# Second attention and the last feed-forward layer in one block

### Which function is being tuned?

```python
x = _layernorm(x + _L0_attn_ref(x, ...))          # full attention, 16 heads
x = _layernorm(x + _L0_ffn_ref(x, ...))           # two local-attention layers with GELU feed-forward
x = _layernorm(x + _L1_attn_ref(x, ...))
x = _layernorm(x + _L1_ffn_ref(x, ...))
# _L1_attn_ref: normalise, project to q, k, v (16 heads of 8), rotary, then
t = 1.0 + qk + 0.5 * qk * qk                      # a Taylor softmax, so keys can be summed into forms first
attn = t / jnp.sum(t, axis=-1, keepdims=True)     # and queries read the sums; @ v, @ w_o
# _L1_ffn_ref: hidden 384, integer weights times 1/127
h = jax.nn.silu(x @ wg.T) * (x @ wu.T)
return h @ wd.T
```

### What was edited?

The separate feed-forward phase is gone; its queues are appended to those of the attention block. Attention's last step (chunks 6 and 7) is written out by hand, with the weight transposes and the first two feed-forward chunks between its operations. The feed-forward tiles reuse tiles and banks of the attention: G lies in CQ, SQ, QR; U0 and U1 in CK and SK; chunk 0 takes other banks than the rest. For chunk 7 all gate and value pairs stand ahead of the down projection of chunk 6, and its own down projection, sum, normalisation and store are in halves of two tiles each. Instead of the closing of the semaphores with barriers, they are released.

```diff
-def phase_ffn(nc, s, start, ended, kept, weights, c, gate, hidden, ln, norm_out, by_act, x_out_d=None, arrived=None, landing=None, following=None):
...
-def phase_l1_attention(nc, s, kept, start, following, ended):
+def phase_l1(nc, s, kept, start, ffn, ended, x_out_d, landing):
...
+        wide = [t[:, :, :, :].rearrange("p u t d -> p u (t d)") for t in (CK, SK)]
+        G, U, FY = (CQ, SQ, QR), (wide[0], wide[1], s.sb("U2", [P, 2, CH])), s.sb("FY", [P, 2, CT, D])
...
+        def pieces(n):
+
+            return [slice(0, CT // 2), slice(CT // 2, CT)] if n == CHUNKS - 1 else [slice(0, CT)]
+
+        def hidden_banks(n, k):
+
+            return ((pF[0], pF[1]), (pK, pV), (pM[0], pM[1]))[k if n else k % 2]
+
+        def turned_in(n):
+
+            return (pV, pZ)[n] if n < 2 else pT
...
+            @block.sync
+            def _(sp):
+                for n in range(CHUNKS):
+                    for i, tiles in enumerate(pieces(n)):
+                        sp.wait_ge(ffn.done, n + i + 1)
+                        sp.dma_start(FfnFeed.rows(x_out_d, n)[:, tiles], X[:, n, tiles]).then_inc(landing.sems[n % 2], 16)
+                sp.wait_ge(landing.sems[0], 16 * CHUNKS // 2)
+                sp.wait_ge(landing.sems[1], 16 * (CHUNKS // 2 + 1))
...
                     step(b)
+
+                def power(n):
+                    reach(pool, ffn.done, n - 1)
+                    for i, tiles in enumerate(pieces(n)):
+                        pool.wait_ge(ffn.var_out, n + i + 1)
+                        nc.gpsimd.tensor_tensor(frstd[:, n % 2, tiles], fveps[:, n % 2, tiles], mhalf[:, tiles], ALU.pow).then_inc(ffn.rstd_out, 1)
+
+                at(power_out, 5)
+                at(power_out, 6)
+                power(0)
+                at(power_out, 7)
                 ended.release()
+                for n in range(1, CHUNKS):
+                    power(n)
...
+                for b in range(-2, B - 1):
                     step(b)
-                pe.wait_ge(ft_ready, PH * CHUNKS)
-                pe.wait_ge(k_spun, CHUNKS)
-                following.turn_weights(pe, (pF[0], pF[1], pK))
-                pe.wait_ge(v_taken, CHUNKS)
-                pe.wait_ge(done, 1)
-                following.turn(pe, pV, ident)
+
+                def turn_weights():
+                    pe.wait_ge(ft_ready, PH * CHUNKS)
+                    pe.wait_ge(k_spun, CHUNKS)
+                    ffn.turn_weights(pe, (pF[0], pF[1], pK))
+
+                def turn(n):
+                    if n == 0:
+                        pe.wait_ge(v_taken, CHUNKS)
+                    elif n == 1:
+                        pe.wait_ge(z_ready, B)
+                    else:
+                        pe.wait_ge(y_taken, CHUNKS)
+                    pe.wait_ge(done, n + 1)
+                    ffn.turn(pe, turned_in(n), ident, n)
+
+                def up(n, k):
+                    gate, value = hidden_banks(n, k)
+                    pe.wait_ge(ffn.ht_ready, n + 1)
+                    if n == 0 and k == 0:
+                        pe.wait_ge(ffn.weights_ready, 3)
+                    if n == 0 and k == 2:
+                        pe.wait_ge(ffn.hid_ready[0], 1)
+                    if n == 1 and k == 0:
+                        pe.wait_ge(ffn.hid_ready[2], 1)
+                    if n == 1 and k == 2:
+                        pe.wait_ge(a_ready, 2 * CHUNKS)
+                    reach(pe, ffn.hid_ready[k], n)
+                    nc.tensor.matmul(gate[:, :], wg[:, k * P:(k + 1) * P], ffn.room["HT"][:, n % 2, :], start=True, stop=True)
+                    nc.tensor.matmul(value[:, :], wu[:, k * P:(k + 1) * P], ffn.room["HT"][:, n % 2, :], start=True, stop=True)\
+                        .then_inc(ffn.made[k], 1)
+
+                def down(n):
+                    pe.wait_ge(ffn.ht_ready, 2)
+                    for k in range(KT):
+                        pe.wait_ge(ffn.hid_ready[k], n + 1)
+                    reach(pe, ffn.y_taken, n)
+                    for tiles in pieces(n):
+                        for t in range(tiles.start, tiles.stop):
+                            bank = pT if tiles.start else pZ
+                            for k in range(KT):
+                                last = nc.tensor.matmul(bank[:, t * P:(t + 1) * P], U[k][:, n % 2, t * P:(t + 1) * P], wd[:, k, :],
+                                                        start=(k == 0), stop=(k == KT - 1))
+                        last.then_inc(ffn.y_made, 1)
+
+                at(mix_z, 6)
+                turn_weights()
+                at(read_out, 6, 0)
+                turn(0)
+                at(read_out, 6, 1)
+                at(turn_out, 6, 0)
+                up(0, 0)
+                at(read_out, 7, 0)
+                at(turn_out, 6, 1)
+                turn(1)
+                up(0, 1)
+                at(turn_a, 6)
+                at(turn_out, 7, 0)
+                at(read_out, 7, 1)
+                at(project, 6)
+                at(turn_out, 7, 1)
+                up(0, 2)
+                at(turn_a, 7)
+                at(project, 7)
+                up(1, 0)
+                up(1, 1)
+                turn(2)
+                down(0)
+                up(1, 2)
+                for n in range(2, CHUNKS - 1):
+                    turn(n + 1)
+                    for k in range(KT - 1):
+                        up(n, k)
+                    down(n - 1)
+                    up(n, KT - 1)
+                for k in range(KT):
+                    up(CHUNKS - 1, k)
+                down(CHUNKS - 2)
+                down(CHUNKS - 1)
 
...
                     step(b)
+
+                def gate_of(n, k):
+                    act.wait_ge(ffn.made[k], n + 1)
+                    reach(act, ffn.hid_ready[k], n)
+                    nc.scalar.activation(G[k][:, :], hidden_banks(n, k)[0][:, :], ACT.Silu, bias=0.0, scale=ffn.C).then_inc(ffn.gated[k], 1)
+
+                at(take_zt, 6)
+                at(take_out, 6, 0)
+                at(take_out, 6, 1)
+                at(norm_out, 5)
+                at(take_out, 7, 0)
+                gate_of(0, 0)
+                gate_of(0, 1)
+                at(take_a, 6)
+                at(take_out, 7, 1)
+                gate_of(0, 2)
+                at(take_a, 7)
+                gate_of(1, 1)
+                gate_of(1, 0)
+                at(norm_out, 6)
+                gate_of(1, 2)
+                at(norm_out, 7)
+                for n in range(2, CHUNKS):
+                    for k in range(KT):
+                        gate_of(n, k)
 
...
                         (shift_in_by, 1, 3))
-                for b in range(-2, B + 1):
+                for b in range(-2, B - 1):
                     step(b)
-                following.take_weights(dve, (pF[0], pF[1], pK))
-                following.take(dve, pV[:, :])
+
+                def take(n):
+                    ffn.take(dve, turned_in(n)[:, :], n)
+
+                def hidden_features(n, k):
+                    dve.wait_ge(ffn.gated[k], n + 1)
+                    if k < 2:
+                        dve.wait_ge(k_added, CHUNKS)
+                    reach(dve, ffn.y_made, n - 1)
+                    nc.vector.scalar_tensor_tensor(U[k][:, n % 2, :], hidden_banks(n, k)[1][:, :], ffn.C, G[k][:, :], ALU.mult, ALU.mult)\
+                        .then_inc(ffn.hid_ready[k], 1)
+
+                def add_rows(n, i=0):
+                    tiles = pieces(n)[i]
+                    dve.wait_ge(ffn.y_made, n + i + 1)
+                    reach(dve, ffn.done, n - 1)
+                    y = (pT if tiles.start else pZ)[:, :].rearrange("p (t d) -> p t d", t=CT)[:, tiles]
+                    nc.vector.scalar_tensor_tensor(FY[:, n % 2, tiles], y, ffn.C, X[:, n, tiles], ALU.mult, ALU.add).then_inc(ffn.y_taken, 1)
+
+                def stats_of(n, i=0):
+                    tiles = pieces(n)[i]
+                    dve.wait_ge(ffn.y_taken, n + i + 1)
+                    reach(dve, ffn.rstd_out, n - 1)
+                    st = Step(dve, ffn.out_step, 2, n + i, ffn.out_passed)
+                    norm_stats(nc, dve, st, fstats[:, tiles], fmv[:, n % 2, tiles], fveps[:, n % 2, tiles], FY[:, n % 2, tiles])                        .then_inc(ffn.var_out, 1)
+                    st.end()
+
+                def norm_rows(n, i=0):
+                    tiles = pieces(n)[i]
+                    dve.wait_ge(ffn.rstd_out, n + i + 1)
+                    for t in range(tiles.start, tiles.stop):
+                        last = nc.vector.tensor_scalar(X[:, n, t, :], FY[:, n % 2, t, :], fmv[:, n % 2, t, 0:1], frstd[:, n % 2, t:t + 1],
+                                                       ALU.subtract, ALU.mult)
+                    last.then_inc(ffn.done, 1)
+
+                at(take_mixed, 6)
+                ffn.take_weights(dve, (pF[0], pF[1], pK))
+                take(0)
+                at(stats_out, 5)
+                at(divide, 6, 0)
+                at(shift_out_by, 5)
+                at(divide, 6, 1)
```

(169 more changed lines are left out.)

### What did one profiled run look like?

The page is one execution under the profiler, slowest core; times in us unless marked ns, Lnnn a source line. Parts: engine busy times, 40 slices in busy tenths (PEclk is TensorE's granted clock), DMA queues, the critical chain, the costliest instruction groups (busy, mean ns, idle before and its releaser), DMA issues. The chain is left out here.

```text
span 1685.5 us, 41148 instructions
## 1 busy us (share of the span) xinstructions
PE 1551.7 (92%) x15050; PEld 797.0 (47%) x15050; DVE 1430.6 (85%) x2980; ACT 1181.0 (70%) x2452; POOL 797.1 (47%) x614
## 2 busy tenths in 40 slices
PE   7799999999999999978999998999999989689787
PEld 4122323222223222235777675667777655445354
DVE  7899999999999999767989996689999969767555
ACT  6288888888888888856887784268887844466521
POOL 6412222222222214338888882288888825644301
PEclk9599999999999999999999999999999999899999
DMA  5214110000000000121223222322242212000001
GB/s 180 66 32 135 35 41 20 21 20 21 20 21 21 21 22 18 35 74 39 58 62 84 58 54 64 82 52 57 59 98 60 55 46 78 13 1 2 1 19 32
DMA packets 125211, 79.11 MB, mean 47 GB/s; under 512 B 51438, under 2 KB 111904, under 8 KB 124758
## 3 DMA queue, kind: packets, MB, share of 16 engines
q1 hardware_dynamic: 122742, 75.24, 17.3%
q10 hardware_dynamic: 1184, 0.71, 0.2%
q0 software_dynamic: 1088, 0.55, 0.2%
HBM read 42.65 MB, written 16.79 MB: 35 GB/s over the span
## 5 line engine op out<-in xcount | busy, mean ns | idle before, releaser
L1323 DVE TENSOR_REDUCE hd_top<-kept_pair 128x1 f32<-128x512 f32 x992 | 605.4, 682 | 26.4 <-PE kept_pair L1142 26.2
L1286 ACT ACTIVATE hd_E<-kept_pair 128x1024 f32<-128x1024 f32 x512 | 524.4, 1025 | 87.9 <-PE kept_pair L1161 66.2
L1178 PE MATMUL kept_pair<-hd_E,l_V 128*32 128x256 f32 x4096 | 327.6, 392 | 18.1 <-ACT hd_O L1261 17.9
L1142 PE MATMUL kept_pair<-l_K,l_Q 48*128 48x512 bf16 x992 | 326.1, 389 | 2.7
L1161 PE MATMUL kept_pair<-l_Q,l_K 50*128 50x512 bf16 x1024 | 310.0, 383 | 2.6 <-ACT hd_E L1286 1.5
L1089 POOL TENSOR_TENSOR hd_inv<-hd_OS,hd_minus 128x16 f32<-128x16 f32 x30 | 87.2, 2907 | 424.8 <-ACT hd_OS L1274 412.2
L2059 POOL TENSOR_TENSOR w_inv<-w_ss,w_mhalf 128x16 f32<-128x16 f32 x64 | 186.3, 2911 | 0.0
L1953 ACT ACTIVATE kept_pair<-kept_pair,w_nb 128x128 f32<-128x128 f32 x512 | 178.0, 363 | 6.5 <-DVE w_nb L2145 4.7
L2048 POOL TENSOR_TENSOR w_C<-w_C,w_N 128x1024 f32<-128x1024 f32 x64 | 151.1, 2360 | 58.5 <-DVE w_N L2119 58.2
L1178 PEld LDWEIGHTS kept_pair<-hd_E,l_V 128*32 128x32 f32 x4096 | 81.8, 108 | 171.0 <-issue 124.6
L1161 PEld LDWEIGHTS kept_pair<-l_Q,l_K 50*128 50x128 bf16 x1024 | 58.9, 94 | 196.5 <-issue 184.5
(11 more groups left out here) (281 smaller groups left out, 2872.9 us busy)
## 6 DMA issues: line engine op xcount, KB each, us to landing
w_VA<-w_V SPq DMA_DIRECT2D x127, 128.0 KB, 2.3
l_Q<-q_parts SPq DMA_DIRECT2D x181, 32.0 KB
l_K<-k_parts SPq DMA_DIRECT2D x168, 32.0 KB
m<-early_rows SPq DMA_DIRECT2D x64, 64.0 KB, 1.7
f_H<-m SPq DMA_DIRECT2D x32, 128.0 KB, 2.7
f_X<-m SPq DMA_DIRECT2D x16, 256.0 KB, 3.1
q_parts<-pj_ptq SPq DMA_DIRECT2D x8, 384.0 KB, 3.2
k_parts<-pj_ptk SPq DMA_DIRECT2D x8, 384.0 KB, 3.2
```

Of the source, the lines that this page charges most:

```text
L1142: nc.tensor.matmul(px[:, :], Q[m.j][rows, m.z, b, t * P:(t + 1) * P], K[m.j][rows, b, k * 512:(k + 1) * 512], start=True, stop=True).then_ ...
L1178: last = nc.tensor.matmul(pO[VW * b:VW * b + VW, cols], V[n.j][:, b * NT + g, :], E[g % SLOTS][:, b, cols], start=(g == 0 and half == 0), ...
L1286: nc.scalar.activation(E[g % SLOTS][:, 2 * k:2 * k + 2, :], pS[k][:, :, :], ACT.Exp).then_inc(exped[k], 1)
L1323: nc.vector.tensor_reduce(top2[m.z][:, ROW_ORDER[q], k:k + 1], pX[slot][:, :], AX.X, ALU.max).then_inc(topped, 1)
```

### What were the times without the change?

| what | before |
|---|---|
| median of 3 runs | 1686.6 us (1685.71 to 1690.15) |
| profiled execution | 1687.59 us, span 1685.5 us |
| mean granted TensorE clock | 0.969 |
| TensorE busy (matmul) | 1551.7 us, 92% |
| VectorE busy | 1430.6 us, 85% |
| ScalarE busy | 1181.0 us, 70% |
| GpSimd busy | 797.1 us, 47% |

### What did the forecast say?

TensorE was taken to bound the feed-forward layer, so only its ends could move: 11.7 + 1.6 - 1.9 = 11.4 us, plus perhaps 0.3 for a closing barrier. Forecast 1675.0 us, range 1672 to 1680.

### Did it help?

Change in run time: -0.84%.

The changed kernel takes 1673.44 us (median of 4, 1671.06 to 1674.56) against 1686.66 us: a ratio of 0.9916, interval 0.9898 to 0.9934, 13.2 us less. The profiled execution took 1672.56 us with a span of 1670.2 us.

What follows compares the result with a forecast made beforehand.

Steps and rivals of the forecast that it cites:

- The gain at the head: Attention's end and feed-forward start: early matmuls and transposes fill 13.2 us of TensorE holes, about 1.5 us stay open, 11.7 us gained.
- Some 1.5 us were to stay open: Head: of 13.2 us to fill on TensorE, about 1.5 stay open, for the mixed Z and a few VectorE turns.
- the lower clock behind the gap: First four gate and value matmuls after attention: 1.71 and 1.63 us per two records against 0.86 later, 1.6 us to gain.
- the idle time was put at 11.6 us: TensorE idle at the head: 6.89 us of the 20 before 1600 and 4.75 us of the next 20.
- The gap of 4.75 us: One TensorE gap, from the last attention norm across the block's end to the next transpose, to be filled.
- The steady middle: Feed-forward layer's steady stretch: TensorE busy 10.00 of 10 us, keeps its matmuls, so only its two ends can move.
- The last projection's wait for VectorE: Tail: the last down projection waited 1.61 us; chunk 6's projection ahead of it covers that, 1.6 us gained.
- VectorE's end: Tail: chunk 6's work delays the halves; VectorE finishes some 6.6 us after TensorE instead of 4.7, 1.9 us lost.
- The halves: Tail: chunk 7's halves begin about 2 us after TensorE's end, behind chunk 6's VectorE work, and buy next to nothing.
- The closing barrier: Kernel's end: a closing barrier goes, perhaps 0.3 us gained.
- A lower clock through the head: Strongest counter-case: first three chunks' eighteen gate and value matmuls cost 0.8 us more each, 14 us, time 1689.

### Why was the prediction right, and where its sizes were off?

The prediction gave 1675.0 us and the kernel took 1673.4, down from 1686.7. The main cause, as forecast, is that the first feed-forward work no longer waits for attention to end and fills time in which TensorE stood idle there. From the matmul that mixes the summed keys Z for the last two chunks to the end of the first feed-forward chunk's down projection (the stretch, below), TensorE did the same work in 24.58 us instead of 37.64; its idle time fell from 11.18 to 0.94 us and its busy time by 2.82.

- **What the 13.06 us are made of.** With chunk 0's gate and value matmuls moved behind attention's last projection the stretch took 29.18 us: their place inside is worth 4.60 us (4.7 us in time on one chip, 1678.24 against 1673.51). With a wait for all of attention's normalised rows put back on top it took 35.50 us: starting chunk 0 without the norms of the last chunks is worth 6.32 us. The other 2.14 us, up to 37.64, were not tried alone; the timelines divide them. Attention's last projection ended 1.40 us sooner, counted from the mixing of Z, with its two last chunks interleaved instead of one behind the other. Between the last norm and the next matmul 0.74 us went, where the block had ended. The transposes of the second chunk moved forward, 0.50 us. Against that, the matmuls behind the gap took 0.49 us less in the kernel before than with the wait put back.
- **The gain at the head, the end of attention and the start of the feed-forward layer, was forecast at 11.7 us and was 13.06.** Two terms were mis-sized. Some 1.5 us were to stay open, and 0.94 did. And the lower clock behind the gap was priced from one gate and one value matmul alone (four records, which the prediction calls four matmuls), 1.6 us, where the busy time of the whole stretch shrank by 2.82: 1.88 by the clock, with the transposes ahead of that pair, and 0.94 at a clock of 1.00, where groups of matmuls that stood alone now follow closely, for which the sum had no term. The other way, the idle time was put at 11.6 us, from windows that begin 2.04 us ahead of the stretch; it was 11.18. The gap of 4.75 us was said to run from the last norm on; that norm ended 3.97 us into it, so most of it was the wait for the norm and not the block's end.
- **The steady middle stays.** TensorE was busy 10.00 of 10 us there in both kernels, as forecast.
- **The last projection's wait for VectorE, 1.61 us, was to vanish; 0.88 remained.** The step that failed overlooked a PSUM bank: the first half of chunk 7's projection writes where chunk 6's result still stands, and waits until VectorE has read it. The gain was 0.73 us.
- **VectorE's end was to move back by 1.9 us against TensorE's and moved by 0.61.** The mechanism was right: chunk 6's sum, statistics and normalisation take 4.54 us (1656.16 to 1660.70) and stand in front of the two halves of chunk 7. But the bank's wait also put TensorE's end later, so that VectorE came to the halves 0.79 us after it, not 2. With the last chunk in the order of the others the end came 1.34 us sooner: the new order costs more on VectorE than it saves on TensorE. The two terms together were forecast at a loss of 0.3 us and came to a gain of 0.12.
- **The halves were to buy next to nothing, and nearly so in this order.** With the last chunk whole the run ended 0.65 us later, 0.18 on VectorE and 0.47 behind it. The change from one store to a smaller last one was not in the sum. The halves are not worthless by themselves: in the order of the other chunks VectorE ended 3.13 us after TensorE with them, against 4.60 us in the kernel before, where the last chunk was whole. The new order hid that gain.
- **The closing barrier was forecast at 0.3 us.** With a whole last store the span ended 5.55 us after VectorE, against 5.81 with the old closing: 0.26.
- **What could have made it slower did not come.** A lower clock through the head would have made it 1689 us; the clock was 1.00 from 1580 to 1620 us in the changed kernel. It does fall where the holes stay open: to 0.64 over 4.78 us with chunk 0's matmuls outside, to 0.56 behind the put-back wait.

On the clock, TensorE: Matmul & The Clock Gate in the Trainium skill says under "What's actually happening" that "the default state is throttled, and activity releases the throttle"; the rows agree, 1.00 in the filled stretch and 0.56 behind a gap of 5.45 us. On the form of the change, Perfetto Trace Analysis in the Trainium skill, section Optimization Strategy, says that regimes limited by different engines may gain from being interleaved; the 4.60 us for the matmuls inside attention's last step agree so far, though that step was limited by a chain through three engines and not by one of them.

### What carries over to other kernels?

The last step of a software-pipelined phase has nothing of its own to overlap, so look there for the first work of the next phase that needs only finished data, and let it wait for its own rows, not for the phase; here the two were worth 4.60 and 6.32 us in a stretch of 37.64. Give the early work banks that the old phase has already left. If that last step holds two chunks, interleave them: here, by the timelines, attention's last projection came 1.40 us sooner. At the very end, before reordering the bottleneck engine's queue to close a wait, walk the queue of the engine that finishes last: 0.73 us won on TensorE cost 2.08 us on VectorE (5.21 against 3.13 us after TensorE's end).

### What was not expected of the hardware?

The granted clock fell with no long pause: with chunk 0's matmuls outside, TensorE's longest idle time in the stretch was 1.07 us, it was busy 0.66 of 2.00 us from 1596 to 1598, and over the next 4.78 us the clock was 0.64. The open holes thus cost 1.69 us in clock beside 2.17 us of idle time. Why the clock fell there is not shown: the kernel before, over the same step of attention, stood idle longer, 6.43 us from 1582.04 to 1600.89 with no gap above 0.91, and kept a clock of 1.00 up to its gap of 4.75 us. And identical heads repeat very closely: 24.58 us in both traces of the changed kernel, 29.18 and 29.19 in the two with chunk 0 outside, while the time up to that stretch scattered by 4.5 us over all traces.
